# Plan of tiles and expert biases made inside the MLP's program, with own queue entries for the last three batches

## What was changed

`entry` and `slot` get four buffers: 0 for the batches sent in the loop, 1 to 3 for the last three. `place` waits for the landed sends only in buffer 0. After the loop VectorE takes choose 14 and place 14 ahead of the norm of batch 15, and TensorE and ScalarE follow that order. `plan`'s instructions run at the end of the MLP's program on VectorE, its constants are made at the program's start, and the bias loads are issued by SyncE in the MLP's third turn. The program `expert_weights` is left out for 16 batches.

```diff
@@ mlp: buffers
-        entry = m.sb("entry", [P, TT, 2, 2])
+        entry = m.sb("entry", [P, SENDS, TT, 2, 2])
...
-        slot = m.sb("slot", [P, TT * 2], I32)
+        slot = m.sb("slot", [P, SENDS, TT * 2], I32)
         iota8 = m.sb("iota8", [P, E])
+        tiles = Plan(nc, ctx, keep, capacity, n_tiles(NB))
...
+        bias_in, bias_up = m.counter("bias_in"), m.counter("bias_up")
...
@@ mlp, SyncE, TensorE, ScalarE
                 if not last:
                     sp.wait_ge(s_norm.sem, s_norm.at(b + 1, 0))
                     load_x1(b + 1)
+                if behind == 2:
+                    sp.dma_start(x_w["b1"][:], din["x_b1"]).then_inc(bias_in.sem, 16)
+                    sp.dma_start(x_w["b2"][:], din["x_b2"].rearrange("(a e) d -> a e d", a=1).to_broadcast([P, E, D])
+                                 ).then_inc(bias_in.sem, 16)
                 sp.wait_ge(piece_lo.sem, piece_lo.at(b, 0))
...
             for a in (NB - 2, NB - 1):
                 transpose_rows(a)
                 gate(a)
-            for a in (NB - 2, NB - 1):
                 prefix(a)
...
             store_rows(NB - 2)
             copy_rows(NB - 2)
             store_x2(NB - 1)
+            weigh(NB - 2)
             store_rows(NB - 1)
             copy_rows(NB - 1)
-            weigh(NB - 2)
             weigh(NB - 1)
...
@@ mlp, VectorE
-            def place(a):
+            def place(a, q=0):
                 n = 13
 
-                dve.wait_ge(sent.sem, sent.at(a, 0))
+                if q == 0:
+                    dve.wait_ge(sent.sem, sent.at(a, 0))
                 dve.wait_ge(counted.sem, counted.at(a, 0))
-                dve.tensor_copy(entry[:, :, :, 0].bitcast(I32), ids[:].unsqueeze(2).to_broadcast([P, TT, 2])
+                dve.tensor_copy(entry[:, q, :, :, 0].bitcast(I32), ids[:].unsqueeze(2).to_broadcast([P, TT, 2])
...
-                    lambda: dve.tensor_copy(slot[:], slotf[:]),
+                    lambda: dve.tensor_copy(slot[:, q, :], slotf[:]),
...
             loop(dve, body)
-            place(NB - 3)
+            place(NB - 3, 1)
             moments_x2(NB - 1)
+            choose(NB - 2)
             deviations(NB + 1, None, NB - 1)
+            place(NB - 2, 2)
             scale_x2(NB - 1)
             shift_x2(NB - 1)
             split_rows(NB - 1)
-            for a in (NB - 2, NB - 1):
-                choose(a)
-                place(a)
+            dve.wait_ge(bias_in.sem, 32)
+            dve.tensor_scalar(x_w["b1"][:, :, FC:], x_w["b1"][:, :, FC:], 1.0, None, ALU.add).then_inc(bias_up.sem, 1)
+            choose(NB - 1)
+            place(NB - 1, 3)
+            tiles.make(dve)
...
@@ mlp, GpSimd
-            def send(a):
+            def send(a, q=0):
                 wait_alone(pool, counted.sem, counted.at(a, 1), pool_passed)
                 wait_alone(pool, route.sem, route.at(a, 20), pool_passed)
                 for t in range(TT):
                     for k in range(2):
                         pool.indirect_dma_start(
                             out=scratch["queue"], out_offset=bass.IndirectOffsetOnAxis(
-                                ap=slot[:, 2 * t + k:2 * t + k + 1], axis=0),
-                            in_=entry[:, t, k, :], in_offset=None
+                                ap=slot[:, q, 2 * t + k:2 * t + k + 1], axis=0),
+                            in_=entry[:, q, t, k, :], in_offset=None
                         ).then_inc(sent.sem, 16)
...
+            tiles.constants(pool)
             loop(pool, body)
-            for a in (NB - 3, NB - 2, NB - 1):
-                send(a)
+            for q, a in enumerate((NB - 3, NB - 2, NB - 1)):
+                send(a, q + 1)
             pool.wait_ge(sent.sem, 16 * 2 * TT * NB)
...
@@ plan() becomes a class; its instructions are the same ones
-def plan(nc, keep, capacity, n_tiles):
+class Plan:
+    def __init__(self, nc, ctx, keep, capacity, n_tiles):
...
+    def constants(self, pool):
...
+    def make(self, dve):
...
...
@@ expert_weights: the loads of x["b1"], x["b2"] and the + 1.0 are gone
@@ program
-            plan(nc, keep, capacity, n_tiles(NB))
-            expert_weights(nc, din, x, NB)
+            if NB < 2 * E:
+                expert_weights(nc, din, x, NB)
```

More of the change, by code:

```diff
@@ L51 @@
 ROWS = 256
+SENDS = 4
 BLANK = 3 * ROWS
@@ L1464, in place @@
                 for k, sign in ((0, 0.5), (1, -0.5)):
-                    dve.tensor_scalar(entry[:, :, k, 1], gap[:], sign, 0.5, ALU.mult, ALU.add).then_inc(route.sem, 1)
+                    dve.tensor_scalar(entry[:, q, :, k, 1], gap[:], sign, 0.5, ALU.mult, ALU.add).then_inc(route.sem, 1)
                 dve.wait_ge(counted.sem, counted.at(a, 1))
@@ L1568, in _ @@
                       allow_small_or_imprecise_dtypes=True).then_inc(ready.sem, 1)
+            tiles.constants(pool)
             loop(pool, body)
-            for a in (NB - 3, NB - 2, NB - 1):
-                send(a)
+            for q, a in enumerate((NB - 3, NB - 2, NB - 1)):
+                send(a, q + 1)
             pool.wait_ge(sent.sem, 16 * 2 * TT * NB)
-def plan(nc, keep, capacity, n_tiles):
-    with ExitStack() as ctx:
+class Plan:
+    def __init__(self, nc, ctx, keep, capacity, n_tiles):
+        self.keep, self.capacity, self.n_tiles = keep, capacity, n_tiles
@@ L1582, in plan @@
         m = Memory(nc, ctx, "plan_")
         row = lambda name, n, dt=F32: m.sb(name, [1, n], dt)
[L1584 to L1631, removed]
@@ new lines, in __init__ @@
+        self.cnt, self.whole, self.cum, self.ones, self.start = (m.sb(n, [P, E]) for n in ("cnt", "whole", "cum", "ones", "start"))
+        self.cnti = m.sb("cnti", [P, E], I32)
+        self.tile, self.ex, self.before, self.first = (row(n, n_tiles) for n in ("tile", "ex", "before", "first"))
+        self.ge = m.sb("ge", [1, n_tiles, E])
+        self.gn = m.sb("gn", [1, n_tiles, E])
+        self.made = m.counter("made")
+        self.planned = m.counter("planned")
+    def constants(self, pool):
+        pool.iota(self.start[:], pattern=[[self.capacity, E]], base=0, channel_multiplier=0,
+                  allow_small_or_imprecise_dtypes=True).then_inc(self.made.sem, 1)
+        pool.iota(self.tile[:], pattern=[[1, self.n_tiles]], base=0, channel_multiplier=0,
+                  allow_small_or_imprecise_dtypes=True).then_inc(self.made.sem, 1)
+        pool.memset(self.ones[:], 1.0).then_inc(self.made.sem, 1)
@@ new lines, in make @@
+    def make(self, dve):
+        per_tile = lambda ap: ap[:].unsqueeze(2).to_broadcast([1, self.n_tiles, E])
+        per_expert = lambda ap: ap[0:1, :].unsqueeze(1).to_broadcast([1, self.n_tiles, E])
+        base, tiles = self.keep["base"], self.keep["tiles"]
+        cnt, whole, cum, ones, cnti = self.cnt, self.whole, self.cum, self.ones, self.cnti
+        tile, ex, before, first, ge, gn = self.tile, self.ex, self.before, self.first, self.ge, self.gn
+        dve.wait_ge(self.made.sem, 3)
+        for n, ins in enumerate((
+            lambda: dve.tensor_tensor(cnt[:], base[:], self.start[:], ALU.subtract),
+            lambda: dve.tensor_scalar(cnti[:], cnt[:], float(ROWS - 1), None, ALU.add),
+            lambda: dve.tensor_scalar(cnti[:], cnti[:], ROWS.bit_length() - 1, None, ALU.logical_shift_right),
+            lambda: dve.tensor_copy(whole[:], cnti[:]),
+            lambda: dve.tensor_tensor_scan(cum[:], ones[:], whole[:], 0.0, ALU.mult, ALU.add),
+            lambda: dve.tensor_scalar(tile[:], tile[:], cum[0:1, E - 1:E], None, ALU.min),
+            lambda: dve.tensor_tensor(ge[:], per_tile(tile), per_expert(cum), ALU.is_ge),
+            lambda: dve.tensor_reduce(ex[:], ge[:], AX.X, ALU.add),
+            lambda: dve.tensor_tensor(gn[:], ge[:], per_expert(whole), ALU.mult),
+            lambda: dve.tensor_reduce(before[:], gn[:], AX.X, ALU.add),
+            lambda: dve.tensor_tensor(first[:], tile[:], before[:], ALU.subtract),
+            lambda: dve.tensor_scalar(first[:], first[:], float(ROWS), None, ALU.mult),
+            lambda: dve.scalar_tensor_tensor(out=first[:], in0=ex[:], scalar=float(self.capacity), in1=first[:],
+                                             op0=ALU.mult, op1=ALU.add),
+            lambda: dve.tensor_scalar(ex[:], ex[:], float(E - 1), None, ALU.min),
+            lambda: dve.tensor_copy(tiles[:, 0, :], ex[:]),
+            lambda: dve.tensor_copy(tiles[:, 1, :], first[:]),
+        )):
+            ins().then_inc(self.planned.sem, 1)
+            dve.wait_ge(self.planned.sem, n + 1)
@@ L1654, in expert_weights @@
         stage = m.sb("stage", [P, PIECE])
-        bias_in, bias_up = m.counter("bias_in"), m.counter("bias_up")
         piece = expert_pieces(din, x, stage)
         jobs = [part for j in range(first, 2 * E) for part in piece(j)]
-        loaded, split, split_hi = (m.counter(n) if jobs else None for n in ("loaded", "split", "split_hi"))
+        loaded, split, split_hi = (m.counter(n) for n in ("loaded", "split", "split_hi"))
```

(6 more changed lines are left out.)

## What the kernel has to compute

```python
h = layernorm(x) * (1 + ca) + sa
x = x + ga * attn_ref(h, ...)                  # attention, mixer, then the dense MLP:
#   x += gelu(layernorm(x) @ mlp_W1 + mlp_b1) @ mlp_W2 + mlp_b2
h = layernorm(x) * (1 + cb) + sb
# experts, for tokens xf = h.reshape(-1, 256):
weights, sel = top_k(xf @ gate_w, k=2);  weights = softmax(weights)
h1 = einsum('ecd,td->tec', dense_1_w, xf) + dense_1_b
y  = einsum('edf,tef->ted', dense_2_w, swiglu(h1)) + dense_2_b
x = x + gb * sum_k(y[sel_k] * weights_k)
```

## The kernel as it stood

| | |
|---|---|
| time, median of 3 runs | 2008.95 us (2008.63 to 2011.93) |
| profiled execution: its own time / its span | 2012.55 us / 2010.8 us |
| PE busy | 1771.6 us, 88% |
| DVE busy | 1438.2 us, 72% |
| POOL busy | 1066.1 us, 53% |
| ACT busy | 974.9 us, 48% |
| granted TensorE clock, mean | 0.945 |
| last expert-weight split of the MLP ends / first product of the experts | 1302.0 us / 1374.6 us into the span |

### Profiler output for the unedited kernel

The page is one execution under the profiler, slowest core; times in us unless marked ns, Lnnn a source line. Parts: engine busy times, 40 slices in busy tenths (PEclk is TensorE's granted clock), DMA queues, the critical chain, the costliest instruction groups (busy, mean ns, idle before and its releaser), DMA issues. The chain is left out here.

```text
span 2010.8 us, 65948 instructions
## 1 busy us (share of the span) xinstructions
PE 1771.6 (88%) x23596; PEld 1382.0 (69%) x23597; DVE 1438.2 (72%) x3305; ACT 974.9 (48%) x1750; POOL 1066.1 (53%) x1262
## 2 busy tenths in 40 slices
PE   3899999999999999698888988806999999999997
PEld 1666777777777777465565665605888888888886
DVE  5877878878878886498888888732666666666665
ACT  2344444444444444355545545304565655556564
POOL 5333334433333333257767677643666666666664
PEclk6999999999999999799988988857999999999998
DMA  4222222222222211244524434303554445454453
GB/s 147 65 70 72 71 71 60 60 62 66 64 63 62 64 53 45 87 142 137 151 93 136 130 110 138 92 11 92 95 95 89 89 92 92 93 91 88 91 94 56
DMA packets 157181, 174.94 MB, mean 87 GB/s; under 512 B 36676, under 2 KB 137735, under 8 KB 156864
## 3 DMA queue, kind: packets, MB, share of 16 engines
q1 hardware_dynamic: 102784, 96.91, 16.9%
q0 software_dynamic: 36352, 56.78, 15.1%
q10 hardware_dynamic: 17856, 18.37, 2.6%
HBM read 109.40 MB, written 53.99 MB: 81 GB/s over the span
## 5 line engine op out<-in xcount | busy, mean ns | idle before, releaser
L1924 POOL DMA_INDIRECT out<-experts_y,experts_entry x144 | 235.6, 1636 | 190.4 <-DVE experts_y L1900 163.3
L1865 DVE TENSOR_SCALAR experts_v<-experts_v 128x512 f32<-128x512 f32 x144 | 74.2, 516 | 219.8 <-ACT experts_v L1839 215.0
L828 ACT ACTIVATE mixer_prob<-mixer_sc 128x1024 f32<-128x1024 f32 x128 | 131.1, 1024 | 182.6 <-PE mixer_sc L682 182.6
L1839 ACT ACTIVATE experts_g<-experts_pg,x_b 128x256 f32<-128x256 f32 x288 | 120.7, 470 | 181.9 <-PE experts_pv L131 180.7
L1914 POOL DMA_INDIRECT experts_rows<-scratch_xs,experts_entry x144 | 172.7, 1199 | 59.2 <-issue 42.7
L937 DVE TENSOR_REDUCE w_mx<-mixer_sc 128x8 bf16<-128x1024 f32 x128 | 156.5, 1222 | 28.4 <-PE mixer_sc L656 28.4
L129 PE MATMUL experts_pg<-experts_xT,x_w 128*128 128x256 f16 x576 | 158.1, 275 | 11.4 <-issue 7.6
L1539 POOL DMA_INDIRECT scratch_queue<-mlp_entry,mlp_slot x128 | 133.7, 1044 | 51.0 <-issue 38.5
L129 PE MATMUL experts_py<-x_w,experts_hh 128*128 x576 | 157.8, 274 | 2.0 <-DVE experts_hl L1877 2.0
L131 PE MATMUL experts_py<-x_w,experts_hl 128*128 x576 | 157.8, 274 | 0.0
L130 PE MATMUL experts_py<-x_w,experts_hh 128*128 x576 | 157.8, 274 | 0.0
(11 more groups left out here) (372 smaller groups left out, 5769.4 us busy)
## 6 DMA issues: line engine op xcount, KB each, us to landing
mixer_x<-in_x SPq DMA_DIRECT2D x64, 128.0 KB, 2.9
w_Kz<-mixer_Kt SPq DMA_DIRECT2D x64, 128.0 KB, 2.6
mixer_hres<-mixer_h SPq DMA_DIRECT2D x16, 512.0 KB, 4.3
scratch_xs<-scratch_mod SPq DMA_DIRECT2D x64, 128.0 KB, 3.5
scratch_x<-mixer_x SPq DMA_DIRECT2D x16, 512.0 KB, 2.9
mlp_xa<-scratch_x SPq DMA_DIRECT2D x16, 512.0 KB, 4.2
mlp_stage<-in_x_w SPq DMA_DIRECT2D x16, 512.0 KB, 4.2
mlp_xb<-scratch_x SPq DMA_DIRECT2D x16, 512.0 KB
```

What stands on the lines that cost most here:

```text
L828: act.activation(prob[:, n % 2, :].rearrange("p (c j) -> p c j", c=2), sc[:, 2:4, :], ACT.Exp, scale=SCALE).then_inc(exped.sem, 1)
L1839: act.activation(dst[:, q, f * ROWS:(f + 1) * ROWS], bank[:, q, f * ROWS:(f + 1) * ROWS], fn, bias=x["b1"][:, bass.ds(e, 1), bias + 2 * q ...
L1865: dve.tensor_scalar(v[:, q, :], v[:, q, :], -8.0, 10.0, ALU.max, ALU.min).then_inc(v_cut.sem, 1)
L1924: pool.indirect_dma_start(out=out, out_offset=bass.IndirectOffsetOnAxis(ap=entry[:, s, t, 0:1].bitcast(I32), axis=0), in_=y[:, s % 2, t, : ...
```

## A guess before measuring

One serial chain of routing, sends and two small programs, with TensorE nearly idle, was taken to set the stretch's length. Savings of 9.6 + 11.8 = 21.4 us, less up to 1, take 2008.95 to about 1988 us, range 1984 to 1994.

## On the chip

Change in run time: -1.2%.

| | before | after |
|---|---|---|
| time, median of 4 runs each | 2009.84 us (2008.63 to 2011.93) | 1985.99 us (1984.53 to 1988.36) |
| ratio, 95% interval | | 0.988, 0.9864 to 0.9895 |
| profiled execution, its own time / span | 2012.55 / 2010.8 us | 1986.95 / 1985.2 us |

The kernel is 23.85 us faster, and by the interval of the ratio the gain lies between 21.1 and 27.3 us. 1988 was forecast, within 1984 to 1994.

A forecast was written before the change was run, and what follows sets the result against it.

The forecast's parts named there:

- What bounds the stretch: Between the dense MLP's last product and the experts' first: one chain of routing, sends and two small programs sets the length.
- The sends, forecast 9.6 us: Last batches' queue entries: own buffers remove waits of 13.7 us, 4 us come back, so the last send starts 9.6 us earlier.
- the estimate for batch 15's choice: On VectorE after the split: no longer hidden behind batch 14's, it waits for transposes and gate products, 4 us.
- GpSimd isn't in the way: Sends of batch 14: eight entries take 10 us and end about 2.5 us before batch 15's entries are ready.
- Behind the last send, forecast 11.8 us: Experts' first load comes one program switch after the last send, 2.6 plus 1 to 1.4 us, so 11.8 us less.
- under the sends, as forecast: The plan's 5.8 us on VectorE was to fit behind the last send.
- The load of the biases in the MLP's third turn: The 1 MB load meets a queue with room there and costs at most 1 us.
- The total: Whole kernel: 21.4 us less up to 1, about 1988 us; faster by over 0.2% with chance 0.95.
- The other side: Expert stage: TensorE rests less, clock 4% lower over 640 us costs 25 us, time 2013; a small chance.

The follow-up runs named there:

- three variants with the same end: Plan and biases alone, against before, 1994.78 us; kernel after with old order and own buffers, 1991.82 us; kernel after with new order and one buffer, 1996.53 us.
- the five variants: Queue part alone 1996.27 us; plan and biases alone 1994.78; kernel after with bias load in its own program 1991.89, with old order 1991.82, with one buffer 1996.53.

## Looking back

### Why the prediction was right, and the step that missed

- **What bounds the stretch.** The forecast said that between the MLP's last product and the experts' first one TensorE has almost nothing to do, and that one chain of routing, sending and two short programs sets the length. So it was. The main cause of the 23.85 us is that this stretch, in which TensorE is all but idle, from the start of `place` of batch 13 (VectorE's step that works out a batch's queue rows) to the experts' first product, is 51.8 us long where it was 72.6 and 75.7 in two traces of the kernel before. The experts' part kept its length (635.7 against 636.2 and 634.4 us) and its granted clock (0.99). With only own buffers and the new order the kernel took 10.7 us less than before, with only the plan and the bias load inside the MLP's program 12.2 us less: both parts count, and together (1.11% by the ratios, 1.2% for the whole change) they add up within the intervals.
- **The sends, forecast 9.6 us.** These are the indirect DMAs by which GpSimd writes the queue entries, eight for a batch. From the place of batch 13 to the end of the last send the traces show 35.8 us against 45.4 and 47.2: 9.6 and 11.3. The waits for landed sends were to go with buffers of their own, and they did. The size was right, and so was the estimate for batch 15's choice, which can't hide any more: VectorE waited 3.86 us for its gate products where 4 were estimated.
- **The step that missed: "GpSimd isn't in the way".** It was to be through with batch 14 some 2.5 us before batch 15's entries were ready. It came 0.9 us after: entries ready at 1322.5, the last send of batch 14 ends at 1323.45. The term behind it was mis-sized: eight sends at 1.26 us take 10 us, but there is a rest of 3.3 us ahead of batch 14's second send, so 12.8. The old trace had that rest too (2.97 us), and the forecast left it out. In the sum it cost half a microsecond, as the two chains are nearly level. But the forecast put the gain down to the buffers and didn't ask what the reordering does. With own buffers and VectorE's old order the entries of batch 15 are ready 2.5 us earlier and the last send still ends 6.1 us later (1991.82 us). With own buffers and the new order the chain is GpSimd's 24 sends, 33 us with that rest, and moving choose and place of batch 14 ahead of the norm keeps it fed. From the place of batch 13 to the end of the last send, the order without the buffers is worth 0.1 us, the buffers without the order 3.0, both together 9.1.
- **Behind the last send, forecast 11.8 us.** From its end to the experts' first load there are 4.57 us, and 3.75 to 3.89 in three variants with the same end; 3.9 were forecast. Before it was 15.7 and 17.0: 11.1 and 12.5 less. With the bias load alone put back into a program of its own this way is 9.06 us long, so the plan with its switch was worth 6.7 us and the bias load with its switch 4.5 to 5.3. The plan now runs on VectorE from 1322.5 to 1328.7, under the sends, as forecast. The load of the biases in the MLP's third turn, for which up to 1 us was taken off, cost nothing: that turn has 24.05 us with and without it.
- **The total.** About 21 us were forecast, 23.85 measured, with an interval of 21.1 to 27.3, so the runs hardly tell the two apart. Part of the difference can be the landings: the sum was built on a trace whose three landings took 8.1 us, a second trace of the same kernel has 10.9, and the change takes two of those three waits away. The stretch is 20.8 us shorter than in the one trace and 23.9 than in the other. Part can be the set of runs. In a set in which the kernel before took 2007.01 us, the kernel with only the bias load put back took 1991.89; less the 4.6 us by which its stretch is longer, that makes some 1987 us for the kernel after, 20 us under before, which is an estimate. The forecast lies inside what landings and sets of runs vary.
- **The other side.** A lower clock in the experts' part, 25 us slower, didn't come: 0.99 was granted before and after.
- **A trap in the comparison.** The first trace of before also holds 4.7 us in the MLP's last turn which the change has nothing to do with: TensorE stood still inside the gate products and was then granted half the clock (29.4 us for the turn where the kernel after has 24.8). In a second trace of before it is 24.3, as in the five variants. Whoever takes the difference of the two first traces, 25.6 us, for the gain puts this accident down to the change; the stretch that the change shortens holds 20.8 of them.

### What to carry to other kernels

Where a buffer is shared by a slow asynchronous step and what fills it, further buffers give only part of their worth until the order of the work keeps the slow step fed: look at both ends of its idle time, and try the two together (here the order alone gave 0.1 us, the buffers alone 3.0, both 9.1). A short program between two long ones stands on the path with its whole length: here 6.7 us for the plan, of which 5.8 are its own work on VectorE, and 4.5 to 5.3 us for a load of the biases. The same work cost nothing under waits that existed anyway. And take a second trace of the kernel before, above all where a stretch differs that the change doesn't touch.

### What the runs showed of the hardware

- An indirect send of 128 entries holds GpSimd 0.96 us, and 0.30 us lie between two; behind the MLP's last turn this pitch of 1.26 us was the same beside a waiting VectorE and one busy with the plan, save single ones of up to 1.7 us. The bar ends before the data have landed: 1.4 to 4.7 us passed from the end of a batch's last send to the instruction that waited for it, and for each of the last three batches it differed by about 1 us between two executions of the same kernel. The Trainium skill says in "Perfetto Trace Analysis", section "DMA Instruction — SWDGE (GPSIMD)", that the end shown is that of making descriptors and not of moving data; the traces agree, with these 1.4 to 4.7 us behind the end.
- Ahead of the second send of batch 14 GpSimd rested 2.97 to 3.3 us, for nothing that the profile shows, in all eight traces, whether it had been idle for 7 us or not at all just before. It stood at this place in the program in every variant, and at no other send behind the MLP's last turn. The Trainium skill says in "Runtime: NRT & Kernel Launch", section "Instruction fetch mechanics", that an engine's code is fetched in blocks by a queue of its own, mostly hidden. In none of these eight rests is a packet of an instruction queue in the trace, so no run here shows that this is the cause; it stays open.
- TensorE's stall in one execution of before, five waits of half a microsecond each within 3.5 us, was followed by some 5 us at the lower clock level (granted 0.50 from 1290 to 1296 us into the span, with products of 0.42 us in place of 0.27); its cause stays open as well.
